# The head of a message-passing kernel interleaved, with one subtraction moved to GpSimd and one cast to ScalarE

### What is the reference?

```python
h = x @ W_in
Wij = ssp(f_ij[:, 0, :] @ W_f1 + b_f1) @ W_f2 + b_f2
x_ij = h[idx_j] * Wij * f_ij_cutoff
agg = jax.ops.segment_sum(x_ij, idx_i, num_segments=n_atoms)
out = ssp(agg @ W_o1 + b_o1) @ W_o2 + b_o2
x = _layernorm(x + out)
# ssp(v) = softplus(v) - log(2); idx_i = src, idx_j = dst
```

### What does the change do?

The batches of h are computed between the three histograms on TensorE, VectorE and GpSimd. The last subtraction of h goes from VectorE to GpSimd, in whose order the transfers of rows and biases stand after batch 3 and the exchanges of the counts after batches 9, 15 and 19. The high parts of the source numbers are formed among the batches. For the edges, the cast of the slots goes from VectorE's step before to ScalarE, after the `Abs` of the next group, with the same waits. The bodies that are only wrapped into a function without a change are cut here; `rows_and_biases` on VectorE holds the casts, maxima and minima of the destination rows and the four operations on the biases.

```diff
@@ GpSimd
+            def rows_and_biases():
+                pool.wait_ge(idx_dve, 1)
+                pool.dma_start(dst16.rearrange("(p a) e -> p (a e)", a=2), row16).then_inc(row_out, 16)
+                pool.wait_ge(idx_dve, 5)
+                pool.dma_start(base_dram.rearrange("o (p a) -> (o p) a", a=2), base_f[:, :]).then_inc(base_out, 16)
...
+            def exchange_counts(r):
                 pool.wait_ge(picked_done, 2 * r + 2)
                 pool.dma_start(counts_dram[r].rearrange("a (i g) b -> (a i) (g b)", i=LOW),
                                picked_sum[:, r, :]).then_inc(count_out, 16)
                 pool.wait_ge(count_out, 16 * (r + 1))
                 pool.dma_start(counts[:, r, :].rearrange("p (a b) -> p a b", a=HIGH),
                                counts_dram[r].rearrange("a p b -> p a b")).then_inc(count_in, 16)
+
+            def h_rest_2(i, c):
+                b, slot = i * NODE_SLOTS + c, c % NODE_SLOTS
+                pool.wait_ge(h_mid, b + 1)
+                nc.gpsimd.tensor_tensor(h_out[:, slot, :, 2, :], h_rest[:, slot, :, :], h_out[:, slot, :, 1, :],
+                                        ALU.subtract).then_inc(h_lo, 1)
+
+            for b in range(BATCHES):
+                h_rest_2(0, b)
+                if b == 3:
+                    rows_and_biases()
+                if b in (9, 15, 19):
+                    exchange_counts((9, 15, 19).index(b))
@@ TensorE
-            for r in range(REGIONS):
+            def count_part(r, groups, whole):
                 pe.wait_ge(indicated, 2 * r + 2)
                 if r:
                     pe.wait_ge(picked_done, 2 * r - 1)
-                for g in range(GROUPS_OF_EIGHT):
+                for g in groups:
                     for n in range(COUNTED[r]):
                         last = nc.tensor.matmul(ps_c[0:BLOCKS, g // 8, g % 8 * P // 2:(g % 8 + 1) * P // 2],
                                                 in_high[:, n * GROUPS_OF_EIGHT + g, :, :].rearrange("p a i -> p (a i)"),
                                                 in_low[:, n * GROUPS_OF_EIGHT + g, :, :].rearrange("p b j -> p (b j)"),
                                                 start=(n == 0), stop=(n == COUNTED[r] - 1))
-                last.then_inc(count_mm, 1)
+                if whole:
+                    last.then_inc(count_mm, 1)
             pe.wait_ge(w_in_loaded, 16)
 
             def h_product(i, c):
...
                     last = nc.tensor.matmul(ps_hx[slot][:, k * FEAT:(k + 1) * FEAT],
                                             x_in[:, slot, k * P:(k + 1) * P], w_in_sb[:, :], start=True, stop=True)
                 last.then_inc(h_mm, 1)
-            over_batches(pe, h_product)
+            half = GROUPS_OF_EIGHT // 2
+            for b in range(BATCHES):
+                if b == 4:
+                    count_part(0, range(GROUPS_OF_EIGHT), True)
+                if b in (8, 14):
+                    count_part(1 + (b == 14), range(half), False)
+                if b in (10, 16):
+                    count_part(1 + (b == 16), range(half, GROUPS_OF_EIGHT), True)
+                h_product(0, b)
@@ ScalarE
+            def slot_step(i, c):
+                if not exists(i, c):
+                    return
+                act.wait_ge(rank_done, (group(i, c) + 1) * TILES_PER_GROUP)
+                if exists(i, c - RING):
+                    act.wait_ge(landed[c % RING], ring_uses(i, c - RING))
+                nc.scalar.copy(row_idx[:, c % RING, :], slot_f[:, c % RING, :]).then_inc(slot_done, 1)
...
                 abs_step(i, c + 1)
+                slot_step(i, c)
                 exp_step(i, c + 1)
@@ VectorE
+            def high_blocks():
+                dve.wait_ge(col_in, 16 * COL_DMAS)
+                nc.vector.tensor_scalar(src_high, src_raw[:, :], 7, None, ALU.arith_shift_right).then_inc(high_done, 1)
+                dve.wait_ge(high_done, 1)
+                nc.vector.tensor_copy(hi_f[:, :], src_high).then_inc(high_done, 1)
+                nc.vector.tensor_copy(src_f[:, :], src_raw[:, :]).then_inc(prep_done, 1)
...
             def h_rest_1(i, c):
                 if not there(i, c):
                     return
                 b, slot = i * NODE_SLOTS + c, c % NODE_SLOTS
                 dve.wait_ge(h_hi, b + 1)
+                if needed(b - NODE_SLOTS + 1):
+                    dve.wait_ge(h_lo, b - NODE_SLOTS + 1)
                 nc.vector.tensor_tensor(h_rest[:, slot, :, :], ps_hx[slot].rearrange("p (k f) -> p k f", k=4),
                                         h_out[:, slot, :, 0, :], ALU.subtract).then_inc(h_r1, 1)
 
-            def h_rest_2(i, c):
-                if not there(i, c):
-                    return
-                b, slot = i * NODE_SLOTS + c, c % NODE_SLOTS
-                dve.wait_ge(h_mid, b + 1)
-                nc.vector.tensor_tensor(h_out[:, slot, :, 2, :], h_rest[:, slot, :, :], h_out[:, slot, :, 1, :],
-                                        ALU.subtract).then_inc(h_lo, 1)
-
-            def h_step(i, c):
-                h_rest_1(i, c)
-                h_rest_2(i, c - 1)
-            over_batches(dve, h_step, lag=1)
+            indicate(0)
+            for b in range(BATCHES):
+                if b == 4:
+                    rows_and_biases()
+                if b in (4, 10):
+                    pick_counts(b // 6)
+                    indicate(b // 6 + 1)
+                if b == 16:
+                    high_blocks()
+                    pick_counts(2)
+                h_rest_1(0, b)
...
-            dve.wait_ge(col_in, 16 * COL_DMAS)
-            src_high = arena[:, 2048:2048 + TILES].bitcast(i32)
-            nc.vector.tensor_scalar(src_high, src_raw[:, :], 7, None, ALU.arith_shift_right).then_inc(high_done, 1)
-            dve.wait_ge(high_done, 1)
-            nc.vector.tensor_copy(hi_f[:, :], src_high).then_inc(high_done, 1)
...
-            def slot_step(i, c):
-                if not exists(i, c):
-                    return
-                dve.wait_ge(rank_done, (group(i, c) + 1) * TILES_PER_GROUP)
-                if exists(i, c - RING):
-                    dve.wait_ge(landed[c % RING], ring_uses(i, c - RING))
-                nc.vector.tensor_copy(row_idx[:, c % RING, :], slot_f[:, c % RING, :]).then_inc(slot_done, 1)
...
                 rank_step(i, c + 1, 3)
-                slot_step(i, c + 1)
                 table_step(i, c)
```

More of the change, by code:

```diff
@@ L153, in gnn_program @@
         picked_sum = head_arena[0:BLOCKS, 4096:4096 + REGIONS * P].rearrange("p (r n) -> p r n", r=REGIONS)
+        src_high = hi_f[:, :].bitcast(i32)
         slot_f = sb("slot_f", [P, RING, TILES_PER_GROUP], f32)
@@ L475, in _ @@
                                ring[:, 0, :, :].rearrange("p t f -> p (t f)")).then_inc(pad_out, 16)
[L476 to L489, removed]
-            for r in range(REGIONS):
+            def rows_and_biases():
[3 more added lines that the diff above has]
+                pool.dma_start(base_dram.rearrange("o (p a) -> (o p) a", a=2), base_f[:, :]).then_inc(base_out, 16)
+                pool.dma_start(span_dram.rearrange("o (p a) -> (o p) a", a=2), span_f[:, :]).then_inc(base_out, 16)
+                pool.wait_ge(bias_dve, 4)
+                for t in range(PARTS):
+                    for b in range(3):
+                        pool.dma_start(bias3[t:t + 1, b, :].rearrange("o (r f) -> o r f", r=4),
+                                       bias_part[:, t, b * FEAT:(b + 1) * FEAT].unsqueeze(1).to_broadcast(
+                                           [1, 4, FEAT])).then_inc(bias_ready, 16)
+                pool.wait_ge(base_out, 32)
+                pool.dma_start(span_row[:, :], span_dram).then_inc(base_in, 16)
+                pool.dma_start(base_lane[:, :], base_dram.to_broadcast([P, SECTIONS])).then_inc(base_in, 16)
+            def exchange_counts(r):
                 pool.wait_ge(picked_done, 2 * r + 2)
@@ new lines, in rows_and_biases @@
+            def rows_and_biases():
+                dve.wait_ge(row_in, 16)
+                nc.vector.tensor_copy(row16, row32).then_inc(idx_dve, 1)
+                by_section = row32.rearrange("p (a e) -> p a e", a=2)
+                nc.vector.tensor_reduce(top_f[:, :], by_section, AX.X, ALU.max).then_inc(idx_dve, 1)
+                nc.vector.tensor_reduce(base_f[:, :], by_section, AX.X, ALU.min).then_inc(idx_dve, 1)
+                dve.wait_ge(idx_dve, 3)
+                nc.vector.tensor_scalar(base_f[:, :], base_f[:, :], float(ROWS - P), None, ALU.min).then_inc(idx_dve, 1)
+                dve.wait_ge(idx_dve, 4)
+                nc.vector.tensor_tensor(span_f[:, :], top_f[:, :], base_f[:, :], ALU.subtract).then_inc(idx_dve, 1)
+                dve.wait_ge(bias_in, 16 * 3)
+                whole, rest = bias_row, bias_rest
+                nc.vector.tensor_copy(bias_part[:, 0, :], whole).then_inc(bias_dve, 1)
+                dve.wait_ge(bias_dve, 1)
```

(7 more changed lines are left out.)

### Where does the old version spend its time?

How to read it: one execution, slowest core, us unless ns; L and a number is a source line. 1 busy time by engine, 2 the same in 40 slices (tenths; PEclk the granted TensorE clock), 3 DMA queues, 4 the chain that set the end, 5 groups by cost and what they waited for, 6 DMA issues and landing times.

```text
span 2695.5 us, 71346 instructions
## 1 busy us (share of the span) xinstructions
PE 2082.2 (77%) x15872; PEld 1702.0 (63%) x16068; DVE 2320.3 (86%) x8514; ACT 1447.7 (54%) x3604; POOL 1773.0 (66%) x1895
## 2 busy tenths in 40 slices
PE   4667666667666658888888888888888888889996
PEld 4545444445444437777777777777777777788875
DVE  6677777777777769999999999999999999978997
ACT  1456566666666655555555555655555555500355
POOL 4177777777777767777777777777777777710143
PEclk9788889888888889999999999999999999999998
DMA  4623333333333336666666666665666666678773
GB/s 149 221 85 93 98 93 99 92 98 92 99 92 99 92 100 191 186 189 192 189 186 187 188 187 186 200 191 185 188 188 186 189 189 191 190 224 255 236 232 129
DMA packets 237854, 435.18 MB, mean 161 GB/s; under 512 B 48843, under 2 KB 76435, under 8 KB 237667
## 3 DMA queue, kind: packets, MB, share of 16 engines
q1 hardware_dynamic: 179776, 309.51, 40.2%
q0 software_dynamic: 56256, 120.64, 12.5%
q10 hardware_dynamic: 1739, 4.09, 0.4%
HBM read 303.95 MB, written 130.09 MB: 161 GB/s over the span
## 4 chain that ended last, share of the span: by engine, by line
DVE 38%; issue 29%; POOL 14%; DVEq 6%; DMA 6%; PE 4%; ACT 1%; SPq 0%; POOLq 0%; ACTq 0%
POOL slots L509 14%; DVE rank_all L1074 9%; DVE arena L1051 6%; DVE next_slot L1077 6%; DVE arena L1095 5%; DMA slots<-arena,row_idx 5%; DVE agg_t L1126 4%; DVE arena L1063 2%; PE ps L721 2%; DVE row_idx L1086 1%; DVEq L1095 1%; DVE pick_bits L1042 1%; DVEq L1111 1%; DVEq L1126 1%; PE ps L596 1%
## 5 line engine op out<-in xcount | busy, mean ns | idle before, releaser
L509 POOL DMA_INDIRECT slots<-arena,row_idx x1664 | 1677.7, 1008 | 637.0 <-issue 499.4
L721 PE MATMUL ps<-arena 128*128 128x128 f32 x5728 | 788.1, 284 | 212.2 <-DVE agg_t L1126 209.4
L721 PEld LDWEIGHTS ps<-arena 128*128 128x128 f32 x5728 | 694.1, 192 | 282.9 <-DVE arena L1095 202.9
L852 ACT ACTIVATE arena<-ps,cut_sb 128x128 f32<-128x128 f32 x1664 | 475.6, 368 | 415.0 <-PE ps L693 412.1
L1074 DVE SCALAR_TENSOR_TENSOR rank_all<-ramp_sb,hi_f,next_slot 128x104 f32<-128x104 f32 x1664 | 531.4, 319 | 64.8 <-DVE row_idx L1086 26.7
L705 PE MATMUL ps<-w_f_sb,arena 128*128 128x128 f32 x3328 | 472.7, 289 | 120.1 <-DVE arena L1051 111.0
L1095 DVE SCALAR_TENSOR_TENSOR arena<-arena,block_low,ramp_sb 128x512 f32<-128x512 f32 x716 | 527.1, 744 | 19.7 <-DMA arena<-slots 19.1
L1077 DVE SCALAR_TENSOR_TENSOR next_slot<-ramp_sb,hi_f,next_slot 128x104 f32<-128x104 f32 x1664 | 535.0, 322 | 0.2
L705 PEld LDWEIGHTS ps<-w_f_sb,arena 128*128 128x128 f32 x3328 | 470.6, 204 | 48.3 <-issue 24.7
L670 PE MATMUL ps<-rbf_in,w_f_sb 128*128 128x512 f32 x832 | 469.1, 647 | 7.0 <-DMA rbf_in<-rbf_t 7.0
L703 PEld LDWEIGHTS ps<-bias,ones 128*128 128x128 bf16 x416 | 40.3, 97 | 560.6 <-DVE arena L1051 493.8
(11 more groups left out here) (111 smaller groups left out, 1050.1 us busy)
## 6 DMA issues: line engine op xcount, KB each, us to landing
arena<-slots SPq DMA_DIRECT2D x716, 264.0 KB
dst_rep_bits<-dst SPq DMA_DIRECT2D x208, 256.0 KB
slots<-arena,row_idx POOLq DMA_INDIRECT x1664
h_win<-h_parts SPq DMA_DIRECT2D x208, 96.0 KB
rbf_in<-rbf_t SPq DMA_DIRECT2D x208, 84.0 KB
h_parts<-agg_t SPq DMA_DIRECT2D x25, 384.0 KB, 3.3
x_in<-x_cols SPq DMA_DIRECT2D x25, 256.0 KB, 4.1
x_in<-x_rows SPq DMA_DIRECT2D x25, 256.0 KB, 2.7
```

The costliest lines, as they stand in the source:

```text
L509: nc.gpsimd.indirect_dma_start(out=slots, out_offset=bass.IndirectOffsetOnAxis(ap=row_idx[:, c % RING, q:q + 1].bitcast(u32), axis=0), in_ ...
L721: last = nc.tensor.matmul(chunk_bank(i, c, r)[:, 0:P], chunk[:, turn(c, r, CHUNK_BUFS), t, 0:FEAT], one_hot[:, turn(c, r, ONE_HOTS), t, :] ...
L852: last = nc.scalar.activation(h_cut[:, c % 2, q, :], ps_h[:, c % 2, q * FEAT:(q + 1) * FEAT], ACT.Copy, scale=cut_sb[:, ds(group(i, c) * T ...
```

### What were the times without the change?

| stretch of the profiled execution | PE busy | DVE busy | ACT busy | POOL busy | clock | DMA share |
|---|---|---|---|---|---|---|
| 0 to 113 us (head) | 60.55 us | 71.86 us | 28.73 us | 29.73 us | 0.88 | 0.59 |
| 500 to 1000 us (edges alone) | 325.67 | 369.89 | 305.58 | 381.98 | 0.87 | 0.32 |
| 1100 to 1500 us (edges and chunks) | 340.14 | 385.80 | 230.76 | 295.27 | 1.00 | 0.63 |
| 2300 to 2500 us (end of the edges, chunks) | 181.50 | 174.82 | 37.20 | 54.90 | 0.99 | 0.74 |

### Did it help?

Faster: a run takes 1.0% less time than it did.

The changed kernel takes 2668.04 us (median of four runs, 2667.06 to 2669.77 us) against 2694.88 us for the kernel before in the same comparison. The ratio is 0.9900, with a 95% interval of 0.9885 to 0.9915: about 27 us faster. The forecast was 2628 us, with a range of 2602 to 2662 us.

What follows compares the result with a forecast made beforehand. Engines idling by turns were to bound the head, GpSimd the first third of the edges, and VectorE, 96.5% busy with GpSimd near, the edges with chunks. Sum: 2693 - 20 - 3 - 42 = 2628 us, range 2602 to 2662 us.

Steps and rivals of the forecast that it cites:

- The cast on VectorE: Edges with chunks, from group 168: moving the cast frees VectorE 0.16 us plus 0.06 us waiting a group; 42 us taken.
- GpSimd as the next limit: Edges with chunks: GpSimd's scatters and issue gaps, 5.35 us a group, might cap the gain at 32 us.
- The head: Before the first scatter: interleaving h with the histograms fills waits, one subtraction leaves VectorE; 20 us from 113 us.
- The edges alone: First third of the edges: GpSimd fills 5.0 of 5.15 us a group, VectorE's cast uses idle time; 0 to 5 us.
- The strongest way to no gain: All 416 edge groups: ScalarE's cast starts each scatter 0.15 us later, 62 us, leaving about 2693 us; same 0.04.

### Why was the prediction wrong?

The direction was right, and the size was not: the kernel takes 2668.0 us instead of the 2628 us of the forecast, a gain of 27 us where 65 us were forecast.

**The cast on VectorE was priced by its duration, which it did not cost.** The step was: 0.16 us for the cast and 0.06 us of waiting behind it, over 248 groups, up to 55 us, of which 42 us were taken. The stretch with chunks gave 14.2 us, 28 us less, and that is the main cause of the miss: the cast stood in a wait, which remained when it was gone. The next rank (the operation that works out slots) reads the counters `next_slot` and starts some 0.46 us after the operation that writes them begins, with the cast between them or without. VectorE's timeline of the kernel before shows it already, in an ordinary step (0.45 us, from 1513.18 to 1513.63) and at the loop's jump, which comes every sixth step (0.90 us):

```profile
1513.18 0.32 DVE L1077 SCALAR_TENSOR_TENSOR next_slot<-ramp_sb,hi_f,next_slot 128x104 f32<-128x104 f32 x1
1513.42 0.16 DVE L1086 CAST row_idx<-slot_f 128x4 int32<-128x4 f32 x1
1513.63 0.33 DVE L1074 SCALAR_TENSOR_TENSOR rank_all<-ramp_sb,hi_f,next_slot 128x104 f32<-128x104 f32 x1
...
1501.54 0.32 DVE L1077 SCALAR_TENSOR_TENSOR next_slot<-ramp_sb,hi_f,next_slot 128x104 f32<-128x104 f32 x1
1501.78 0.16 DVE L1086 CAST row_idx<-slot_f 128x4 int32<-128x4 f32 x1
1502.44 0.33 DVE L1074 SCALAR_TENSOR_TENSOR rank_all<-ramp_sb,hi_f,next_slot 128x104 f32<-128x104 f32 x1 [0.51 <-DVE row_idx L1086]
```

With only the cast put back on VectorE and the new head kept, in an ordinary step that interval was 0.47 us against 0.46 us, and the kernel took 2690.2 us against 2668.0 us. What was saved came mostly at the jump, 0.93 us against 0.54 us. With the cast on ScalarE and the first one-hot of the step moved between the two, nothing added or left out, the kernel took 2620.3 us: the wait itself was worth 48 us, nearly what had been forecast for the cast. And with the one-hot there, the cast on VectorE cost 59 us (2679.6 us), by then more than its duration. VectorE bound the stretch in both kernels, as the step had it, but "busy" there included an instruction inside a dependence, and taking it out left the dependence.

The Trainium skill, in "VectorE: DVE Perf Modes", section "The DRAIN you can't avoid", reports the same time for eight copies with a semaphore after each and with one only after the last, and concludes that "the semaphore costs nothing extra here". For these operations that doesn't hold. In the trace of the changed kernel an operation with no such dependence starts 0.24 us after one that lasts 0.32 us, and the one that waits for it 0.46 us after it: waiting for it costs 0.22 us, and the measurement decides.

**GpSimd as the next limit was there, but not yet met.** The step was that four scatters and their pauses, 5.35 us, might cap the gain. Pauses of the waiting kind were in that sum. When VectorE was made faster by the one-hot moved ahead of the rank, the pauses fell from 1.43 us (210.7 / 147) to 1.22 us a group, and a group took 5.23 us.

**The head was overrated.** The step was 20 us out of the 31 us in which TensorE waited for the indicators; 10.7 us came. In the trace after, VectorE's histogram work, with that on rows and biases, fills three stretches of 15.5, 6.7 and 6.3 us (20.5 to 36.0, 50.0 to 56.7 and 70.2 to 76.5 us) in which it does nothing for h; 21 batches share the 46.6 us between and behind them, 2.2 us each, which is no faster than the 25 batches of before in some 52 us. What was gained lies in TensorE's count products, for which VectorE no longer waits (14.0 us of waiting before, 2.1 us after), and in the first four batches. No single engine explains the rest. On the chain that ended last, the loads of x had the largest share before (36.8% from 56 to 106 us), and in the new head it is GpSimd's subtraction (19.2% from 36 to 96 us). Cutting VectorE's histogram work finer left the first scatter at 116.2 us, and taking the subtraction back from GpSimd, with three batches finished ahead of the histogram work, gave 118.7 us, with new waits of 9.8 us. The finer cut and the subtraction on VectorE together, without these three early ones, gave 111.6 us, with TensorE waiting 9.95 us for indicators in one place. So behind one hold stood another. With the finer cut in place, the subtraction on VectorE instead of GpSimd was worth 4.6 us at the first scatter and nothing in the total (2667.8 us against 2667.1 us); in the order of the change its price stays open, as does which edit would bring the full 20 us. The head as a whole is worth little in the total: with the new head and the cast on VectorE the ratio to before is 0.9981 (0.9970 to 0.9992), about 5 us. Its first scatter comes 11 us sooner than before, at 114.6 us, and the part after its last scatter takes 4.0 us more (326.7 us against 322.7 us); why the end gives part of it back wasn't followed up.

**The edges alone were about right, for a reason that the step didn't have.** The step gave 0 to 5 us (3 us in the sum), since GpSimd sets the pace and VectorE had idle time in front of the cast. 4.8 us came. A scatter takes 977 ns instead of 986 ns, and 987 ns when only the cast is put back: 0.04 us a group over 168 groups is 6 us. So the gain goes with shorter scatters, and not with VectorE's time. How the cast on VectorE lengthens them stays open: in the kernel before, the 84 scatters that run beside a cast take 0.98 us on average, no more than the others, while scatters of over 1.00 us are 100 of 465, 54 of 468 without the cast on VectorE, and 102 of 465 with it put back.

**The strongest way to no gain didn't come.** It was that the cast on ScalarE would start each scatter some 0.15 us later. The pauses between GpSimd's scatters in the edges alone stayed at 1.22 us a group (142.0 us over 116.5 groups before, 143.0 us over 117.3 groups after), none longer than 0.3 us.

### What carries over to other kernels?

Price an instruction on a full engine from start to start of its neighbours, not by its duration: what counts is the interval from the instruction ahead to the one behind, and whether those two depend on each other. A small operation between a writer and its reader can be free, as the cast was here in five steps of six, so look for such pairs first, and put independent work of the next step between them; here one exchanged pair of lines was worth 48 us where moving a cast to another engine gave 14 us in the same stretch. Work that an experiment finds free can become expensive as soon as the wait it hides in is filled.

### What did the runs show of the hardware?

A small operation of VectorE in front of a loop's jump cost far more than its 0.17 us. Ahead of the jump the interval from `next_slot` to the next rank was 0.93 us with the cast and 0.54 us without it; with the one-hot ahead it was 0.93 us from `next_slot` to the one-hot with the cast, and 0.24 us in the jumps without it. No run separates why. Even without the cast on VectorE, a step with a jump takes 5.94 us against 5.35 us for the others, some 24 us over 41 jumps.

GpSimd stands still beside VectorE's indicators (`TENSOR_SCALAR`, bf16 in and out): a subtraction beside 21 of them took 4.69 us instead of 1.15 us. In the changed kernel these lines of GpSimd and of VectorE fall together:

```profile
53.11 4.69 POOL L504 TENSOR_TENSOR agg_t<-agg_t 128x512 bf16<-128x512 f32 x1 [4.15 <-ACT agg_t L836]
57.74 0.57 POOL L495 DMA_DIRECT2D counts_dram<-agg_t  x1
```

```profile
52.46 2.71 DVE L972 TENSOR_SCALAR arena<-high 128x512 bf16<-128x512 bf16 x13
55.08 1.70 DVE L977 TENSOR_SCALAR arena<-low 128x512 bf16<-128x512 bf16 x8
```

The subtraction ends at 57.80 us, 1.0 us after the last indicator, so hardly any of its usual 1.15 us was done between them. With the histogram work cut finer, an issue of a transfer on GpSimd, 0.53 us elsewhere, took 4.71 us beside the indicators in the same way. The Trainium skill, in "SBUF — State Buffer", section "SBUF: two separate sides", calls the ports that VectorE and GpSimd share an exclusive lock, which a two-port operation of VectorE holds for its whole length while GpSimd is blocked. These lines agree with it.
